# Batched residual product with a gathered matrix: all gathers queued without waits, three slots, result over x in place

**Trace summary.** How to read it: one execution, slowest core, us unless ns; L and a number is a source line. 1 busy time by engine, 2 the same in 40 slices (tenths; PEclk the granted TensorE clock), 3 DMA queues, 4 the chain that set the end, 5 groups by cost and what they waited for, 6 DMA issues and landing times.

```text
span 67.4 us, 738 instructions; the slowest of 8 cores (61.9 to 67.4 us)
## 1 busy us (share of the span) xinstructions
PE 54.9 (81%) x228; PEld 41.4 (61%) x228; DVE 30.4 (45%) x46; ACT 18.1 (27%) x23; POOL 10.2 (15%) x17
## 2 busy tenths in 40 slices
PE   1999949990099992799999807999999999999930
PEld 0334338760177880688888506778888888889920
DVE  0130092403190003999807999999804124042320
ACT  1700472130540009920049967900000000000000
POOL 3018777810000000741000000000000000000000
PEclk9999999999955999999999999559999999999999
DMA  0258858998998999319998999694000029604322
GB/s 0 5 15 107 317 122 185 175 117 163 352 262 160 177 384 416 156 19 219 384 243 204 379 364 442 282 418 170 0 0 0 0 97 423 258 10 156 134 100 78
DMA packets 3219, 12.63 MB, mean 187 GB/s; under 512 B 528, under 2 KB 784, under 8 KB 2320
## 3 DMA queue, kind: packets, MB, share of 16 engines
q1 hardware_dynamic: 2160, 8.26, 39.1%
q0 software_dynamic: 912, 4.19, 24.1%
q10 hardware_dynamic: 144, 0.13, 0.6%
HBM read 8.39 MB, written 4.19 MB: 187 GB/s over the span
## 4 chain that ended last, share of the span: by engine, by line
DMA 38%; PE 35%; issue 10%; DVE 7%; POOL 3%; ACT 2%; DVEq 0%; POOLq 0%; ACTq 0%; SPq 0%
DMA x_in<-x 12%; PE y_sum L235 12%; DMA t_in<-table,chunk_index 12%; PE y_sum L236 12%; PE y_sum L237 12%; DMA t_in<-table,partition_index 11%; DMA token<-tokens 3%; DVE x_low L286 3%; DVE t_low L293 2%; POOL t_in L161 2%; ACT t_high L272 2%; POOL t_in L155 1%; DVE y_out L365 1%; DVE half_index L317 0%; DVE matrix L313 0%
## 5 line engine op out<-in xcount | busy, mean ns | idle before, releaser
L235 PE MATMUL y_sum<-x_high,t_low 128*128 128x512 f32 (+1 forms) x36 | 14.0, 388 | 2.3 <-DVE x_low L286 2.3
L286 DVE TENSOR_TENSOR x_low<-x_in,x_high 128x1024 fp32r<-128x1024 f32 (+1 forms) x10 | 9.9, 1006 | 12.6 <-ACT x_high L263 6.1
L200 PE MATMUL y_sum<-x_high,t_high 128*128 128x512 f32 x32 | 9.9, 431 | 5.9 <-ACT t_high L259 3.2
L300 DVE TENSOR_TENSOR y_out<-y_sum,x_in 128x512 f32<-128x512 f32 x15 | 9.8, 684 | 10.4 <-PE y_sum L237 10.4
L236 PE MATMUL y_sum<-x_low,t_high 128*128 128x512 f32 (+1 forms) x36 | 13.8, 384 | 0.0
L237 PE MATMUL y_sum<-x_high,t_high 128*128 128x512 f32 (+1 forms) x36 | 13.7, 381 | 0.0
L293 DVE TENSOR_TENSOR t_low<-t_in,t_high 128x1024 fp32r<-128x1024 f32 (+1 forms) x9 | 9.2, 1042 | 6.8 <-ACT t_high L259 4.3
L200 PEld LDWEIGHTS y_sum<-x_high,t_high 128*128 128x128 f32 x32 | 6.2, 204 | 8.4 <-issue 7.3
L235 PEld LDWEIGHTS y_sum<-x_high,t_low 128*128 128x128 f32 x36 | 7.1, 197 | 4.0 <-issue 2.7
L205 PE MATMUL y_sum<-x_low,t_high 128*128 128x512 f32 x32 | 9.5, 416 | 0.0
L210 PE MATMUL y_sum<-x_high,t_low 128*128 128x512 f32 x32 | 8.7, 390 | 0.0
(11 more groups left out here) (28 smaller groups left out, 17.5 us busy)
## 6 DMA issues: line engine op xcount, KB each, us to landing
out<-y_out SPq DMA_DIRECT2D x3, 1024.0 KB, 4.8
x_in<-x SPq DMA_DIRECT2D x2, 1024.0 KB, 6.7
x_in<-x SPq DMA_DIRECT2D x3, 512.0 KB, 7.5
out<-y_out SPq DMA_DIRECT2D x3, 256.0 KB, 2.5
x_in<-x SPq DMA_DIRECT2D x2, 256.0 KB, 6.2
out<-y_out SPq DMA_DIRECT2D x1, 128.0 KB, 1.8
out<-y_out ACTq DMA_DIRECT2D x1, 128.0 KB, 1.9
t_in<-table,chunk_index POOLq DMA_INDIRECT x3, 8.0
```

Of the source, the lines that this page charges most:

```text
L200: nc.tensor.matmul(y_sum[b][:, m], t_high[b][:, c, m * P:(m + 1) * P], x_high[b][:, c], start=(c == 0), stop=False)
L235: nc.tensor.matmul(bank, low, x_high[s][:, c, columns], start=(c == 0), stop=False)
L286: nc.vector.tensor_tensor(x_low[b % CUTS][:, c:c + tiles], x_in[b][:, c:c + tiles], x_high[b % CUTS][:, c:c + tiles].bitcast(F32), ALU.sub ...
L300: nc.vector.tensor_tensor(y_out[b][:, m], y_sum[b % CUTS][:, m], x_in[b][:, m], ALU.add).then_inc(y_ready, HALVES)
```

**Timings so far.**

| what | value |
|---|---|
| time, three runs | 66.13, 69.0, 69.58 us (median 69.0) |
| span of the profiled execution, slowest core | 67.4 us |
| spans of the eight cores | 61.9 to 67.4 us |
| TensorE busy | 54.9 us (81%) |
| VectorE, ScalarE busy | 30.4 us (45%), 18.1 us (27%) |
| DMA | 12.63 MB, mean 187 GB/s; HBM read 8.39 MB |

**Computes.**

```python
x = x + einsum('bij,bjk->bik', T[itok_B_1_98 - 1], x)
# x: (32, 512, 512) f32; itok_B_1_98: (32,) int32 in 1..98; T: (100, 512, 512) f32
```

**Patch.**

- The table is laid out by partition first, then by matrix, so that one index (partition x 100 + token - 1) serves every gather of a batch; pieces of T[0] are taken by an offset into the row.
- All gathers are issued one after the other with no wait but the index: T[0] as chunk 0, chunk 1 and a pair, T[1], T[2], T[3] whole (8 KB a row).
- x[0] is loaded as two pairs ahead of the gathers; x[1], x[2], x[3] whole, once the third, fifth and sixth gather have been begun on GpSimd.
- The cut operands have three slots instead of two; batch 2 is multiplied chunk by chunk like 0 and 1, and batch 3 alone tile by tile. The casts and cuts are of one chunk each.
- The sum with x is written over x_in and stored from there; y_out is gone. There are 21 matmuls on zeros instead of 24. Waits are attached to instructions.

Of the tensor, scalar and vector parts only the new code is shown.

```diff
+++ after.py
@@ -18,29 +18,27 @@
 N = 512
 K = 100
 TILES = D // P
-CUTS = 2
-WARM_MATMULS = 24
+SLOTS = 3
+BANKS = 2
+WARM_MATMULS = 21
 HALVES = 2
 HALF = N // HALVES
 LAST = BC - 1
-STREAMED = CUTS
-PAIRS = 2
-PAIR = TILES // PAIRS
-assert BC == 4 and STREAMED == 2
+FIRST = P
+assert BC == 4 and TILES == 4
+
+
+PIECES = {0: (1, 1, 2), 1: (4,), 2: (4,), 3: (4,)}
...
-    table = nc.dram_tensor("table", [K * P * TILES, D], F32, kind="ExternalInput").ap()
+    table = nc.dram_tensor("table", [P * K, TILES * D], F32, kind="ExternalInput").ap()
     out = nc.dram_tensor("out", [BC, P, TILES, N], F32, kind="ExternalOutput").ap()
-    table_by_half = table.rearrange("r (h n) -> (r h) n", h=HALVES)
-    table_by_pair = table.rearrange("(r c) n -> r (c n)", c=PAIR)
-    table_by_partition = table.rearrange("(r c) n -> r (c n)", c=TILES)
...
         x_in = [sb(f"x_in{b}", [P, TILES, N], F32) for b in range(BC)]
         t_in = [sb(f"t_in{b}", [P, TILES, D], F32) for b in range(BC)]
-        y_out = [sb(f"y_out{b}", [P, TILES, N], F32) for b in range(BC)]
-        x_high = [sb(f"x_high{s}", [P, TILES, N], F32R) for s in range(CUTS)]
-        x_low = [sb(f"x_low{s}", [P, TILES, N], F32R) for s in range(CUTS)]
-        t_high = [sb(f"t_high{s}", [P, TILES, D], F32R) for s in range(CUTS)]
-        t_low = [sb(f"t_low{s}", [P, TILES, D], F32R) for s in range(CUTS)]
+        x_high = [sb(f"x_high{s}", [P, TILES, N], F32R) for s in range(SLOTS)]
+        x_low = [sb(f"x_low{s}", [P, TILES, N], F32R) for s in range(SLOTS)]
+        t_high = [sb(f"t_high{s}", [P, TILES, D], F32R) for s in range(SLOTS)]
+        t_low = [sb(f"t_low{s}", [P, TILES, D], F32R) for s in range(SLOTS)]
...
         @block.sync
         def _(sp):
-
             sp.dma_start(token[:], tokens).then_inc(token_loaded, 16)
 
-
-            sp.wait_ge(zeros_ready, 1)
-            for c in range(PAIR):
-                sp.dma_start(x_in[0][:, c], x[0, :, c]).then_inc(x_chunk_loaded[c], 16)
-
-
-            sp.wait_ge(t_half_loaded[0], 16)
-            sp.dma_start(x_in[0][:, PAIR:], x[0, :, PAIR:]).then_inc(x_pair_loaded[0][1], 16)
-            for h in range(PAIRS):
-                sp.wait_ge(t_chunk_loaded[PAIR + h], 16)
-                pair = slice(h * PAIR, (h + 1) * PAIR)
-                sp.dma_start(x_in[1][:, pair], x[1, :, pair]).then_inc(x_pair_loaded[1][h], 16)
-            sp.wait_ge(t_pair_loaded[1], 16)
-            sp.dma_start(x_in[2][:], x[2]).then_inc(x_loaded[2], 16)
-            sp.wait_ge(t_loaded[2], 16)
-            sp.dma_start(x_in[3][:], x[3]).then_inc(x_loaded[3], 16)
-
-            stores = 0
+            sp.dma_start(x_in[0][:, 0:2], x[0, :, 0:2])._wait_ge(zeros_ready, 1).then_inc(x_loaded[0, 0], 16)
+            sp.dma_start(x_in[0][:, 2:4], x[0, :, 2:4]).then_inc(x_loaded[0, 2], 16)
+            sp.dma_start(x_in[1][:], x[1])._wait_ge(gather_begun, 3).then_inc(x_loaded[1, 0], 16)
+            sp.dma_start(x_in[2][:], x[2])._wait_ge(gather_begun, 5).then_inc(x_loaded[2, 0], 16)
+            sp.dma_start(x_in[3][:], x[3])._wait_ge(gather_begun, 6).then_inc(x_loaded[3, 0], 16)
+
             for b in range(LAST):
-
-                sp.wait_ge(y_ready, (b + 1) * TILES * HALVES)
-                sp.dma_start(out[b], y_out[b][:]).then_inc(y_stored, 16)
-                stores += 1
+                sp.dma_start(out[b], x_in[b][:])._wait_ge(y_ready, (b + 1) * TILES).then_inc(y_stored, 16)
             for m in range(TILES - 1):
-
-                sp.wait_ge(y_ready, (LAST * TILES + m + 1) * HALVES)
-                sp.dma_start(out[LAST, :, m], y_out[LAST][:, m]).then_inc(y_stored, 16)
-                stores += 1
-
-            sp.wait_ge(y_ready, BC * TILES * HALVES - 1)
-            sp.dma_start(out[LAST, :, TILES - 1, :HALF], y_out[LAST][:, TILES - 1, :HALF]).then_inc(y_stored, 16)
-            stores += 2
-
-            sp.wait_ge(y_stored, stores * 16)
+                sp.dma_start(out[LAST, :, m], x_in[LAST][:, m])._wait_ge(
+                    y_ready, LAST * TILES + m + 1).then_inc(y_stored, 16)
+            sp.dma_start(out[LAST, :, TILES - 1, :HALF], x_in[LAST][:, TILES - 1, :HALF])._wait_ge(
+                y_ready, BC * TILES).then_inc(y_stored, 16)
+
+            sp.wait_ge(y_stored, (LAST + TILES + 1) * 16)
 
         @block.gpsimd
         def _(pool):
-
-            nc.gpsimd.iota(half_row[:], [[1, HALVES]], base=0, channel_multiplier=TILES * HALVES).then_inc(rows_ready, 1)
-            nc.gpsimd.iota(chunk_row[:], [[1, TILES]], base=0, channel_multiplier=TILES).then_inc(rows_ready, 1)
-            nc.gpsimd.iota(pair_row[:], [[1, PAIRS]], base=0, channel_multiplier=PAIRS).then_inc(rows_ready, 1)
-            nc.gpsimd.iota(partition_row[:], [[0, BC]], base=0, channel_multiplier=1).then_inc(rows_ready, 1)
-
-            pool.wait_ge(half_index_ready, 1)
-            for h in range(HALVES):
-                pool.indirect_dma_start(
-                    t_in[0][:, 0, h * HALF:(h + 1) * HALF], None, table_by_half,
-                    bass.IndirectOffsetOnAxis(ap=half_index[:, h:h + 1], axis=0)).then_inc(t_half_loaded[h], 16)
-
-            pool.wait_ge(chunk_index_ready, 1)
-            for c in range(1, TILES):
-                pool.indirect_dma_start(
-                    t_in[0][:, c], None, table,
-                    bass.IndirectOffsetOnAxis(ap=chunk_index[:, c:c + 1], axis=0)).then_inc(t_chunk_loaded[c], 16)
-
-            pool.wait_ge(pair_index_ready, 1)
-            for h in range(PAIRS):
-                pool.indirect_dma_start(
-                    t_in[1][:, h * PAIR:(h + 1) * PAIR].rearrange("p c n -> p (c n)"), None, table_by_pair,
-                    bass.IndirectOffsetOnAxis(ap=pair_index[:, h:h + 1], axis=0)).then_inc(t_pair_loaded[h], 16)
-
-
-            pool.wait_ge(partition_index_ready, 1)
-            pool.wait_ge(x_pair_loaded[1][1], 16)
-            pool.indirect_dma_start(
-                t_in[2][:].rearrange("p c n -> p (c n)"), None, table_by_partition,
-                bass.IndirectOffsetOnAxis(ap=partition_index[:, 2:3], axis=0)).then_inc(t_loaded[2], 16)
-            pool.wait_ge(x_loaded[2], 16)
-            pool.indirect_dma_start(
-                t_in[3][:].rearrange("p c n -> p (c n)"), None, table_by_partition,
-                bass.IndirectOffsetOnAxis(ap=partition_index[:, 3:4], axis=0)).then_inc(t_loaded[3], 16)
+            nc.gpsimd.iota(row_number[:], [[0, 1]], base=-1, channel_multiplier=K).then_inc(row_number_ready, 1)
+
+            for b in range(BC):
+                c = 0
+                for i, chunks in enumerate(PIECES[b]):
+                    gather = pool.indirect_dma_start(
+                        t_in[b][:, c:c + chunks].rearrange("p c n -> p (c n)"), None, table,
+                        bass.IndirectOffsetOnAxis(ap=index[:, b:b + 1], axis=0),
+                        element_offset=c * D, engine_sem=gather_begun)
+                    if (b, i) == (0, 0):
+                        gather._wait_ge(index_ready, 1)
+                    gather.then_inc(t_loaded[b][i], 16)
+                    c += chunks
 
...
         @block.tensor
         def _(pe):
+            for w in range(WARM_MATMULS):
+                warm = nc.tensor.matmul(y_sum[1][:, 0].rearrange("p (r n) -> p r n", r=N // P), zeros[:],
+                                        zeros[:].unsqueeze(1).broadcast_to([P, N // P, P]), start=True, stop=True)
+                if w == 0:
+                    warm._wait_ge(zeros_ready, 1)
+
+            def tile(b, m):
+                return y_sum[b % BANKS][:, m]
+
+            def columns(m):
+                return slice(m * P, (m + 1) * P)
+
+
+            pe.wait_ge(x_low_ready, 1)
+            for tiles in (range(1), range(1, TILES)):
+                pe.wait_ge(t_high_ready, 1 + (tiles[0] > 0))
+                for m in tiles:
+                    nc.tensor.matmul(tile(0, m), t_high[0][:, 0, columns(m)], x_high[0][:, 0], start=True, stop=False)
+                    nc.tensor.matmul(tile(0, m), t_high[0][:, 0, columns(m)], x_low[0][:, 0], start=False, stop=False)
+            pe.wait_ge(t_low_ready, 1)
+            for m in range(TILES):
+                nc.tensor.matmul(tile(0, m), t_low[0][:, 0, columns(m)], x_high[0][:, 0], start=False, stop=False)
+
+            for b in range(LAST):
+                s = b % SLOTS
                 for c in range(TILES):
+                    if b == 0 and c == 0:
+                        continue
+                    chunk = b * TILES + c + 1
+                    pe.wait_ge(x_high_ready, chunk)
+                    pe.wait_ge(t_high_ready, chunk + 1)
+                    for m in range(TILES):
+                        if c == 0 and b >= BANKS:
+                            pe.wait_ge(y_ready, (b - BANKS) * TILES + m + 1)
+                        nc.tensor.matmul(tile(b, m), t_high[s][:, c, columns(m)], x_high[s][:, c],
+                                         start=(c == 0), stop=False)
```

(213 more changed lines are left out.)

57 lines of the change are left out of this document (removed).

**Effect.** The edit saved 6.0% of the run time.

The kernel after takes 62.52 us (median of 4 runs, 62.17 to 63.34) against 67.78 us (66.13 to 69.58) for the kernel before: a ratio of 0.940, 95% interval 0.934 to 0.947. The forecast was 63.5 us, range 60.5 to 67.3.

A forecast was written before the change was run, and what follows sets the result against it. Loads bound the kernel before until 41 us, then TensorE; with waits removed, batch 0 from near 10 us, four batches ending near 57 us, lower clock and 3 us tail give 61 to 62 us span; forecast 63.5 us, range 60.5 to 67.3.

The forecast's parts named there:

- The sum: Whole kernel: batch 0 from near 10 us, four batches of 10.9 us, stalls, 1 to 2 us lower clock, 3 us tail: 61 to 62 us.
- the early pair: Start of batch 0: all of x[0] is loaded ahead of it, so it starts somewhat later than before, near 10 us.
- The step that failed: Loads of T[1..3] and x[1..3]: removing their waits lets them queue at once, T[1] landing near 23 us, T[2] near 31.
- a DMA share of 0.68: Kernel before, 26 to 34 us: DMA engines only 0.68 busy, since the waits let the queues run dry.
- its other side: Loads queued at once: x[1..3] take bandwidth from T[0] and T[1], batch 1 begins at 31 us, 70.5 us; slower given 0.06.
- The third slot: Cut operands: a third slot lets batch 2 be cast while batch 1 multiplies; no separate size given.
- The rate of the loads: All loads: 8.39 MB at about 250 GB/s from 5 us, ending near 38 us.
- The lower clock: TensorE's matmuls: some run at a lower granted clock, adding 1 to 2 us to the span.

**Why the prediction was right in time and partly wrong in cause.**

The time was right: 63.5 us forecast, 62.52 us measured, and the way it went too. The sum, first matmul, four batches of 10.9 us, stalls, lower clock, 3 us of tail, nearly held: batch 1 was to follow at 23 to 24 us and began at 23.2 to 26.0 us, batch 2 at 35 (37.2 on the slowest core), batch 3 at 46 (48.1), and the span was 61.8 us on the slowest core and 60.3 us at the median, where 61 to 62 was named for an average core. Part of this is luck: the forecast credited the gain to a step that in fact cost time, and gave no credit to the two that made it.

**The main cause of the outcome** is in two things that the change brings together. First, x[0]'s second pair is loaded ahead of the gathers, in larger first loads: with the first loads as before (x[0]'s second pair behind the first piece of T[0], x[1] in pairs, T[0] and T[1] in smaller pieces), the changed kernel, with the waits between loads put back, took 61.8 us on cores at full clock (mean granted clock 0.94 or more) instead of 57.5, and moving that one pair ahead brought it to 59.3. Whole runs agree: 65.4 us with the late pair, 61.4 us with it ahead. On one core the late pair needed 7.81 us to land beside the gathers and TensorE stood 3.0 us inside batch 0; all eight cores stood there for 1.7 to 3.5 us. The forecast named the early pair only as a delay of batch 0's start, which it was too, by about 1 us. Second, batch 2 is cast, cut and multiplied by chunks: with it done whole as before, the same kernel took 59.4 instead of 57.5 us. Together that is 4.3 + 1.9 = 6.2 us, and 57.5 + 6.2 = 63.7 us is close to the 62.8 to 63.5 us of the kernel before on such cores. That the two add up was not tried in one kernel, and the chips of these runs differed by up to 0.7 us. The result over x in place, the casts of one chunk and the three matmuls on zeros fewer were not tried singly either; the sum leaves them little. From this gain the change gives back about 2.6 us, by its lack of waits.

**The step that failed** is the one the prediction built on, that the gain is in removing the waits between loads. Put back in the changed kernel, they made its cores at full clock faster, 57.5 us against 60.1 to 60.3, and with smaller pieces of T besides a whole run took 60.84 us where the changed kernel took 62.17 at least; taken out of the kernel before, they made it slower, 69.4 us against 65.8 to 66.6, cores at full clock 65.9 against 63.5. The prediction read a DMA share of 0.68 as lost time. But with the waits in place the changed kernel had shares of 0.70 to 0.83 from 18 to 26 us on its four cores at full clock, and no wait of TensorE there: what matters is when the next piece needed lands, not whether the queues are full. With everything queued, x[1] shares the DMA engines with the last pair of T[0] and with T[1]. On the eight cores the pair is cast at 15.0 to 18.5 us, with the waits at 12.3 to 13.3 us, and T[1] at 21.6 to 24.6 us, with the waits at 15.5 to 16.7 us; there x[1] is the later of the two, at 19.2 to 20.6 us. After its first matmul TensorE waits 0 to 3.8 us, with the waits not at all. The Trainium skill ("DMA: Bandwidth & Descriptors", section "Queues, rings and completion order") says that each DMA engine takes turns between the queues for which it has work, a packet at a time. This agrees with a gather of T[0] that is slowed by loads of x issued after it. The prediction named this competition as its other side, at 70.5 us; the terms that it gave for it, 31 us, 33 us and a tail of 3 us, add up to 67 us. The competition was real, and cost the changed kernel 2.6 us. The kernel before without its waits did end on that side, but its trace does not lay this to the competition: T[2] was cast at 31.2 to 35.4 us there and at 30.2 to 34.7 us with the waits, and only the first matmul came later, by 1.1 us.

**The third slot** was to let batch 2 be cast while batch 1 multiplies. With two slots the kernel ran 61.91 us, as fast as with three: T[2] was cast from 28 us on, batch 0's product was done by then, and the wait for a free slot ended first. What it was credited with belongs to the order by chunks.

**The rate of the loads** was taken as 250 GB/s from the stretches of before; it was 304 to 324 from 10 to 34 us on the slowest core, 296 to 339 on all. The loads ended some 5 us earlier than the 38 us forecast, but T[1] was cast at 21.6 to 24.6 us where its landing was forecast for 23. Two errors nearly cancel here: 23 us at 250 GB/s from 5 us on is 4.5 MB, while by an estimate from the slowest core's rates (279 GB/s from 5 to 10 us, then 304 and 324) 6.0 MB had been moved when it cast T[1] at 24.6 us. The bytes came faster, and more of them were not yet needed. Why the rate was lower before at the same DMA share is not settled. The smaller pieces are part of it: only with smaller T pieces the rate in 10 to 18 us was 253 to 304 GB/s, against 286 to 334 with large ones, the waits kept in both; in the kernel before with all waits out it was 111 to 222. The table's layout made no clear difference with large pieces; its part with small pieces was not tried.

**The lower clock** was sized rightly for after at 1 to 2 us. What wasn't said is that it is part of the gain. The granted clock fell to 1.2 GHz shortly after TensorE had waited: on the slowest core of the kernel before after 3.2 us (batch 0) and 2.3 us (batch 2), in two stretches that cost 3.4 us; on that of the changed kernel once, after the wait of 2.4 us at its first matmul, at a cost of 1.7 us. Between the two slowest cores the shorter waits so gave 4.1 us and the clock 1.7 us beside them. The Trainium skill ("TensorE: Matmul & The Clock Gate", section "What's actually happening") has two levels, 1.2 and 2.4 GHz, set by how busy the array has been; the matmuls of these traces, 0.43 us each in such a stretch and 0.23 us outside, agree. The wait at the first matmul is longer than before (2.4 against 1.0 us). The early pair of x[0] accounts for much of it: moved ahead alone in the kernel before, it put the first matmul at 10.1 to 11.2 us instead of 9.1 to 9.9. The part of the three matmuls on zeros fewer was not tried.

**Moving x[0]'s second pair alone** in the kernel before gained nothing: 64.2 against 63.1 us. The wait inside batch 0 went away, but the first matmul came about 1 us later, T[2] was still cast at 31.7 to 34.7 us, and on one core TensorE waited 3.6 us for batch 2's cuts. The first part paid only where later batches could take up the time. What of the 4.3 us of the first loads is left beside the late pair (1.8 us) was split no further than that the T pieces alone cost 1.2 us. Large first loads with the waits kept had cores at 0.85 to 0.86 in all four runs (65.0 to 65.4 us), so the time of that kernel with all cores at full clock stays open.

**What to carry to other kernels.**

A queue that runs dry is no loss in itself: look for the piece that the busiest engine waits for next, and keep transfers that aren't needed yet from sharing the DMA engines with it. A piece needed soon belongs ahead of the queued rest even at some cost: the early pair of x[0] delayed the first matmul by about 1 us and took away waits of 1.7 to 3.5 us. Starting a batch by chunks was worth 1.9 us here, another buffer nothing. When a part of a change is tried alone in the old kernel and gives nothing, look whether the wait has moved to the next stage before the part is called worthless.

**What was not expected of the hardware.**

The 16 DMA engines showed a busy share of 0.81 to 0.91 while moving 111 to 222 GB/s in 10 to 18 us (kernel before without its waits), and 0.99 to 1.03 with 304 to 333 GB/s in the changed kernel: the share alone says little of the rate. In the changed kernel the granted clock fell on the five cores that had waited 2.3 to 3.3 us at their first matmul, and on none of the three that had waited 1.0 to 2.0 us there; yet a wait of 2.8 us inside batch 0 was followed by no fall, and with the waits between loads put back a core that had waited 2.3 us kept 1.00.
